# Routing terms and deviations in accumulator banks, paired edge clears, and a new order of all engines' work in an attention and conditional-convolution kernel

**Profiler page.** The page is one execution under the profiler, slowest core; times in us unless marked ns, Lnnn a source line. Parts: engine busy times, 40 slices in busy tenths (PEclk is TensorE's granted clock), DMA queues, the critical chain, the costliest instruction groups (busy, mean ns, idle before and its releaser), DMA issues.

```text
span 439.2 us, 8966 instructions
## 1 busy us (share of the span) xinstructions
PE 414.9 (94%) x2575; PEld 360.5 (82%) x2575; DVE 359.6 (82%) x778; ACT 303.1 (69%) x942; POOL 262.4 (60%) x245
## 2 busy tenths in 40 slices
PE   6888798999999999999999999999999999999987
PEld 5887687978888788979898888879798988778777
DVE  4574989798998989898989999898989798997540
ACT  2586685769695887868695959778686968654131
POOL 4646465749394957768494948576584849252330
PEclk8699998999999999999999999999999999999999
DMA  6420224324435151626253351606262422424331
GB/s 191 182 98 2 96 98 147 143 95 171 166 128 209 65 229 43 242 96 241 96 198 140 126 208 57 261 16 239 95 239 96 180 108 96 193 96 193 142 147 48
DMA packets 19078, 61.64 MB, mean 140 GB/s; under 512 B 3025, under 2 KB 4321, under 8 KB 19041
## 3 DMA queue, kind: packets, MB, share of 16 engines
q1 hardware_dynamic: 19040, 61.21, 37.0%
HBM read 19.29 MB, written 8.39 MB: 63 GB/s over the span
## 4 chain that ended last, share of the span: by engine, by line
PE 42%; DVE 22%; issue 16%; ACT 13%; POOL 3%; DMA 3%; DVEq 1%; ACTq 0%; SPq 0%
PE ps_conv L1357 15%; PE ps_y L1289 6%; PE ps_att L1257 5%; DVE w_full L1089 4%; ACT expert_raw L694 4%; DVE q_exp L912 3%; DMA xa<-in_x_dram 3%; DVE route_terms L1043 3%; PE ps_y L1279 3%; POOL w_lo L544 2%; ACT qk L608 2%; ACT squares L581 2%; PE ps_qkv L1238 2%; ACT x_hi L598 2%; PE ps_qkv L1239 2%
## 5 line engine op out<-in xcount | busy, mean ns | idle before, releaser
L608 ACT ACTIVATE qk<-ps_qkv,scale 128x256 f32<-128x256 f32 x128 | 54.3, 470 | 8.0 <-PE ps_qkv L1240 4.3
L700 ACT ACTIVATE w_hi<-w_full 128x1152 fp32r<-128x1152 f32 x16 | 18.7, 1168 | 54.7 <-DVE w_full L1095 54.7
L551 POOL TENSOR_TENSOR left_hi<-zeros 128x32 fp32r<-128x32 f32 x16 | 8.5, 529 | 79.8 <-DMA right_lo<-img_lo 79.8
L544 POOL TENSOR_TENSOR w_lo<-w_full,w_hi 128x1152 fp32r<-128x1152 f32 x16 | 42.7, 2670 | 12.9 <-ACT w_hi L700 8.0
L499 POOL TENSOR_TENSOR x_lo<-x,x_hi 128x1024 fp32r<-128x1024 f32 x16 | 38.4, 2397 | 14.1 <-ACT x_hi L598 14.1
L1238 PE MATMUL ps_qkv<-wqk_hi,x_hi 128*128 128x256 f32 x128 | 41.5, 324 | 1.8 <-ACT qk L608 1.8
L525 POOL TENSOR_TENSOR scale<-ssq,minus_half 128x8 f32<-128x8 f32 x16 | 26.2, 1638 | 28.4 <-DVE ssq L970 28.4
L667 ACT ACTIVATE y_scaled<-ps_y 128x128 f32<-128x128 f32 x128 | 33.3, 292 | 12.0 <-PE ps_y L1289 12.0
L1357 PE MATMUL ps_conv<-img_hi,w_hi 128*128 128x512 f32 (+1 forms) x96 | 37.4, 404 | 3.7 <-POOL w_lo L544 2.1
L1357 PE MATMUL ps_conv<-left_lo,w_hi 128*128 128x512 f32 (+2 forms) x96 | 40.6, 424 | 0.0
L1357 PE MATMUL ps_conv<-right_hi,w_hi 128*128 128x512 f32 (+2 forms) x96 | 38.0, 397 | 0.0
(11 more groups left out here) (176 smaller groups left out, 1342.5 us busy)
## 6 DMA issues: line engine op xcount, KB each, us to landing
xa<-in_x_dram SPq DMA_DIRECT2D x16, 512.0 KB, 4.0
xb<-in_x_dram SPq DMA_DIRECT2D x16, 512.0 KB, 4.7
left_hi<-img_hi SPq DMA_DIRECT2D x16, 511.5 KB, 3.0
right_hi<-img_hi SPq DMA_DIRECT2D x16, 511.5 KB, 4.1
left_lo<-img_lo SPq DMA_DIRECT2D x16, 511.5 KB, 2.9
right_lo<-img_lo SPq DMA_DIRECT2D x16, 511.5 KB, 3.7
out_dram<-expert_raw SPq DMA_DIRECT2D x15, 512.0 KB, 2.9
expert_raw<-_conv_expert_weight_dram SPq DMA_DIRECT2D x1, 1728.0 KB, 9.1
```

The costliest lines, as they stand in the source:

```text
L544: nc.gpsimd.tensor_tensor(w_lo[p][:, :, :].rearrange("p t o -> p (t o)"), w_full[:, :], w_hi[p][:, :, :].bitcast(F32).rearrange("p t o -> ...
L608: nc.scalar.activation(qk[:, t, :], ps_qkv[t % 2][:, 0:QK], ACT.Copy, scale=scale1[:, t:t + 1]).then_inc(qkv_done, 1)
```

**Starting point.**

| | us |
|---|---|
| median of 3 runs | 441.21 |
| lowest, highest | 437.83, 441.52 |
| the profiled execution | 440.93 |
| its span in the trace | 439.2 |
| TensorE busy | 414.9 (94%) |
| VectorE busy | 359.6 (82%) |
| ScalarE busy | 303.1 (69%) |
| GpSimd busy | 262.4 (60%) |

**Computes.**

```python
def _gn(v, G=32, eps=1e-05): ...            # group norm over (4 channels, H, W)
def attention(x, g1, w_qkv, mem_kv, w_out, b_out, g2):      # b, c, h, w = 16, 128, 32, 32
    qkv = jnp.einsum('oc,bchw->bohw', w_qkv, _rmsnorm(x, g1)).reshape(b, 3, 4, 32, h * w)
    q, k, v = (qkv[:, 0], qkv[:, 1], qkv[:, 2])
    k = jnp.concatenate([mk, k], axis=-1); v = jnp.concatenate([mv, v], axis=-1)   # 4 memory columns
    q = jax.nn.softmax(q, axis=-2) * 32 ** (-0.5)
    k = jax.nn.softmax(k, axis=-1)
    context = jnp.einsum('bhdn,bhen->bhde', k, v)
    out = jnp.einsum('bhde,bhdn->bhen', context, q).reshape(b, 128, h, w)
    return _rmsnorm(jnp.einsum('oc,bchw->bohw', w_out, out) + b_out[None, :, None, None], g2)
def cond_conv(x, expert_weight, rconv_w, rconv_b, fc_w, fc_b):
    pooled = x.reshape(b, c, 4, h // 4, 4, w // 4).mean(axis=(3, 5))
    y = jax.nn.relu(jnp.einsum('bcij,rc->brij', pooled, rconv_w) + rconv_b[None, :, None, None])
    y = jax.nn.relu(y.reshape(b, -1) @ fc_w.T + fc_b).reshape(b, 3, c)
    w = jnp.einsum('bkc,kocij->bocij', jax.nn.sigmoid(y), expert_weight)     # a 3x3 filter of each image
    return jax.vmap(_conv_per_sample)(x, w)                                  # padding 1
x = x + attention(_gn(x), ...)
x = x + cond_conv(_gn(x), ...)
```

**Modification.** The sum of routing product and bias (`route_y`), and the squared deviations (`dev_sq`), are written into a PSUM bank and read from there, no longer from SBUF. The differences from the group mean are taken from the bank of the means, so they don't need its negated copy first. The next means in that bank wait for the routing sums. The shifted high and low images lie side by side in one tile, and GpSimd clears the edge of both in one operation, two operations instead of four. The lists of a step on GpSimd, ScalarE, VectorE and TensorE are put in another order; on TensorE the second half of the image transposes is parted from the first, and the convolution's 54 products are dealt out anew. What is left out here moves the same tiles to other columns, or adapts the views of the shifted images.

```diff
--- before.py
+++ after.py
...
@@ -110,7 +110,6 @@
         nmean = [sb(f"nmean{p}", [128, 2]) for p in range(2)]
         gmean2 = [sb(f"gmean2_{p}", [128, 1]) for p in range(2)]
         dev = sb("dev", [128, 2])
-        dev_sq = sb("dev_sq", [128, 2])
         spread = sb("spread", [128, 2])
         gvar = sb("gvar", [128, 2])
         rstd = [sb(f"rstd{p}", [128, 2]) for p in range(2)]
@@ -160,7 +159,6 @@
         pooled = sb("pooled", [128, SP * SP])
         pooled_c = sb("pooled_c", [128, SP * SP])
         route_prod = sb("route_prod", [128, RC, SP * SP])
-        route_y = sb("route_y", [128, RF + 1])
         route_terms = sb("route_terms", [128, K, RF + 1])
         route_sum = sb("route_sum", [128, K])
         route_zr = sb("route_zr", [128, K])
@@ -176,10 +174,10 @@
         img_lo = [sb(f"img_lo{p}", [128, H, W], F32R) for p in range(2)]
 
 
-        left_hi = [sb(f"left_hi{p}", [128, H, W], F32R) for p in range(2)]
-        left_lo = [sb(f"left_lo{p}", [128, H, W], F32R) for p in range(2)]
-        right_hi = [sb(f"right_hi{p}", [128, H, W], F32R) for p in range(2)]
-        right_lo = [sb(f"right_lo{p}", [128, H, W], F32R) for p in range(2)]
+        left = [sb(f"left{p}", [128, 2, H, W], F32R) for p in range(2)]
+        right = [sb(f"right{p}", [128, 2, H, W], F32R) for p in range(2)]
+        left_hi, left_lo = ([left[p][:, k, :, :] for p in range(2)] for k in range(2))
+        right_hi, right_lo = ([right[p][:, k, :, :] for p in range(2)] for k in range(2))
 
 
         spare = expert_raw[:, :, :].rearrange("o k f -> o (k f)")
@@ -192,6 +190,10 @@
         ps_y = psum("ps_y", [128, 1024])
         ps_att = psum("ps_att", [128, 512])
         ps_stat = psum("ps_stat", [128, 512])
+        dev_sq = ps_stat[:, 4:6]
+
+
+        route_y = ps_stat[:, 0:RF + 1]
 
 
         consts_loaded = sem("consts_loaded")
...
@@ -547,16 +548,16 @@
 
             def image_edges(b, p):
                 pool.wait_ge(shifted[p], 32 * (b - p) + 64)
-                for img, column in ((left_hi, 0), (left_lo, 0), (right_hi, W - 1), (right_lo, W - 1)):
-                    last = nc.gpsimd.tensor_tensor(img[p][:, :, column:column + 1], zeros[:, :].unsqueeze(2), zeros[:, :].unsqueeze(2), ALU.add)
-                last.then_inc(edges_done, 1)
+                blank = zeros[:, :].rearrange("p (k h w) -> p k h w", k=2, w=1)
+                nc.gpsimd.tensor_tensor(left[p][:, :, :, 0:1], blank, blank, ALU.add)
+                nc.gpsimd.tensor_tensor(right[p][:, :, :, W - 1:W], blank, blank, ALU.add).then_inc(edges_done, 1)
 
             def step(t, p):
                 do(rms1, t, p, 3)
                 do(routing_products, t, p, 5)
-                do(x_scale, t, p, 3)
                 turn(inverse_deviations, t, p, 2)
                 do(gn1_shift, t, p, 2)
+                do(x_scale, t, p, 3)
                 do(normalise1, t, p, 2)
                 do(rms2, t, p, 4)
                 do(image_edges, t, p, 5)
@@ -728,39 +729,39 @@
                 do(filters_first, t, p, 4)
                 do(qkv_evacuate, t, p, 2, 6)
                 do(qkv_evacuate, t, p, 2, 7)
-                do(results, t, p, 5, 0)
                 once(expert_evacuate, t, 2, 0)
                 once(expert_evacuate, t, 2, 1)
-                once(expert_evacuate, t, 2, 2)
-                once(expert_evacuate, t, 2, 3)
                 once(expert_evacuate, t, 3, 6)
                 once(expert_evacuate, t, 3, 7)
+                do(high1, t, p, 1)
+                do(results, t, p, 5, 0)
+                once(expert_evacuate, t, 2, 2)
                 do(filters_high, t, p, 4)
+                do(squares1, t, p, 1, 0)
+                once(expert_evacuate, t, 2, 3)
                 do(q_exponent, t, p, 2)
-                do(high1, t, p, 1)
-                do(squares1, t, p, 1, 0)
-                do(memory_factor, t, p, 2)
+                once(memory_weights, t, 1)
                 do(k_exponent, t, p, 2)
                 do(squares1, t, p, 1, 1)
                 do(x_copy, t, p, 1, 0)
                 do(results, t, p, 5, 1)
-                once(expert_evacuate, t, 2, 4)
-                once(expert_evacuate, t, 2, 5)
-                once(memory_weights, t, 1)
+                do(x_copy, t, p, 1, 1)
+                do(memory_factor, t, p, 2)
                 do(k_x_evacuate, t, p, 2)
+                do(x_k_evacuate, t, p, 2)
                 do(k_denominator, t, p, 2)
-                do(x_copy, t, p, 1, 1)
-                do(x_k_evacuate, t, p, 2)
-                once(expert_evacuate, t, 3, 8)
                 do(q_evacuate, t, p, 2, 0)
                 do(qkv_evacuate, t, p, 1, 0)
                 do(qkv_evacuate, t, p, 1, 1)
                 do(q_evacuate, t, p, 2, 1)
+                once(expert_evacuate, t, 2, 4)
+                do(qkv_evacuate, t, p, 1, 2)
+                do(gn2_mean, t, p, 3)
                 do(image_high, t, p, 3)
-                do(gn2_mean, t, p, 3)
-                do(qkv_evacuate, t, p, 1, 2)
+                once(expert_evacuate, t, 2, 5)
                 do(qkv_evacuate, t, p, 1, 3)
                 do(squares2, t, p, 2)
+                once(expert_evacuate, t, 3, 8)
 
             run_steps(act, step)
 
...
@@ -824,9 +825,11 @@
                 v.tensor_scalar(nmean[p][:, c], ps_stat[:, c], -1.0, None, ALU.mult).then_inc(nmean_done, 1)
 
             def differences(j, p):
-                dve.wait_ge(nmean_done, j + 1)
+                dve.wait_ge(gmean_ps, j + 1)
+                if past(j, 1):
+                    dve.wait_ge(dev_sq_done, j)
                 c = columns(j)
-                v.tensor_tensor(dev[:, c], meanvar[:, c, 0], nmean[p][:, c], ALU.add).then_inc(dev_done, 1)
+                v.tensor_tensor(dev[:, c], meanvar[:, c, 0], ps_stat[:, c], ALU.subtract).then_inc(dev_done, 1)
 
             def squared_differences(j, p):
                 dve.wait_ge(dev_done, j + 1)
@@ -1029,6 +1032,8 @@
                 dve.wait_ge(route_y_ps, b + 1)
                 if past(b, 1):
                     dve.wait_ge(route_sum_done, b)
+                if not past(b, 1):
+                    v.memset(route_y[:, RF:RF + 1], 1.0)
                 v.tensor_tensor(route_y[:, 0:RF].rearrange("p (r s) -> p r s", s=SP * SP),
                                 ps_stat[:, 0:RF].rearrange("p (r s) -> p r s", s=SP * SP),
                                 rconv_bias[:, :].unsqueeze(2).to_broadcast((128, RC, SP * SP)), ALU.add).then_inc(route_y_done, 1)
@@ -1040,7 +1045,7 @@
                     dve.wait_ge(route_sum_done, b)
                     dve.wait_ge(route_zr_done, b)
                 for k in range(K):
-                    last = v.scalar_tensor_tensor(route_terms[:, k, :], route_y[:, :], 0.0, fc[:, k, :], ALU.max, ALU.mult,
+                    last = v.scalar_tensor_tensor(route_terms[:, k, :], route_y, 0.0, fc[:, k, :], ALU.max, ALU.mult,
                                                   accum_out=route_sum[:, k:k + 1])
                 last.then_inc(route_sum_done, 1)
 
@@ -1105,39 +1110,39 @@
                 do(residual1, t, p, 3)
                 do(gn2_stats, t, p, 3)
                 do(rms1, t, p, 1)
+                once(memory_keys, t, 1)
                 do(gn2_aggregate, t, p, 3)
                 do(gn2_pool, t, p, 3)
+                turn(differences, t, p, 0)
+                do(k_sums, t, p, 2)
                 turn(means, t, p, 0)
-                do(k_sums, t, p, 2)
-                turn(differences, t, p, 0)
+                turn(squared_differences, t, p, 0)
                 do(memory_scale, t, p, 2)
-                turn(squared_differences, t, p, 0)
+                do(context_mask, t, p, 2)
+                turn(spreads, t, p, 0)
+                do(mix_start, t, p, 2)
                 do(gn2_centre, t, p, 3)
-                turn(spreads, t, p, 0)
-                once(memory_keys, t, 1)
-                do(context_mask, t, p, 2)
-                do(mix_start, t, p, 2)
+                do(mix_evacuate, t, p, 2)
                 turn(variances, t, p, 0)
-                do(mix_evacuate, t, p, 2)
-                once(constants, t, 0)
                 do(gn1_stats, t, p, -1)
-                once(memory_context, t, 1)
                 do(route_bias, t, p, 3)
                 do(route_sums, t, p, 3)
+                once(memory_context, t, 1)
                 do(route_relu, t, p, 3)
+                once(constants, t, 0)
                 do(rms2_mean, t, p, 2)
+                do(gn1_aggregate, t, p, -1)
                 do(gate_sum, t, p, 3)
                 do(gate_reciprocal, t, p, 3)
+                once(memory_mix, t, 1)
                 do(gate_scale, t, p, 3)
                 do(image_low, t, p, 3)
-                do(gn1_aggregate, t, p, -1)
-                once(memory_mix, t, 1)
                 do(filters_second, t, p, 3)
                 do(k_halves, t, p, 1)
                 do(filters_third, t, p, 3)
-                do(q_maximum, t, p, 1)
```

(121 more changed lines are left out.)

1 line of the change is left out of this document (removed).

**Forecast.** TensorE was taken to set the time once the convolution runs. Gains of 1 + 1.5 + 1.2 + 1, nearly 5 us, less something for new waits, gave 437 us as likeliest, range 430.5 to 444.

**After the run.** The kernel now needs 2.8% less time.

The changed kernel takes 427.67 us (median; 427.29 to 428.4), the kernel before 440.84 us in the same comparison: a ratio of 0.9717, 95% interval 0.9691 to 0.9743. The profiled span fell from 439.2 to 426.7 us.

| | before | after | difference |
|---|---|---|---|
| start to the 4th mark, us | 95.92 | 91.17 | -4.75 |
| 4th to 16th mark, us | 287.50 | 280.23 | -7.27 |
| distance of two marks there, mean, us | 23.96 | 23.35 | -0.61 |
| 16th mark to the end, us | 55.78 | 55.28 | -0.50 |
| VectorE busy, us | 359.6 | 346.2 | -13.4 |

What follows compares the result with a forecast made beforehand.

Steps and rivals of the forecast that it cites:

- so fewer waits can give only about 1 us in the whole middle: Middle steps: TensorE is busy nearly throughout and its number of products stays, so fewer waits give only about 1 us.
- Filters and images ready earlier: Shorter side work readies them half a microsecond to 1.3 us earlier; TensorE seldom waits for them, so only both ends count.
- Terms read from accumulator banks cost VectorE about what they cost now, and it is not the limit.: VectorE's terms: reading them from accumulator banks costs about the same as now, and VectorE does not limit the kernel.
- One bubble of about 0.1 us fewer: some 1.5 us over 15 steps.: TensorE's steps: about six groups of transposes and plain products between rounded ones instead of seven, giving some 1.5 us.
- The start, "may return 1 us": Before the first convolution TensorE lacks 14 us in 74.80 us; new places of key contexts and routing may return 1 us.
- The end, "about 1.2 us": Last image's routing product stands behind about 17 convolution products instead of 22, taking up most of a 1.37 us gap.
- The way to slower: Later second-half image transposes delay ScalarE ahead of key-context eviction: 0.5 us TensorE waiting in 16 steps, 449 us; slower 0.20.

**Why the prediction was wrong.**

The prediction had the direction right and the size wrong: it expected 437 us, in a range of 430.5 to 444, and the kernel takes 427.67 us. Of the 12.5 us that the profiled span fell by, 7.3 us were won between the 4th and the 16th step, 4.75 us before, and 0.5 us behind.

**The main cause.** The step was set by a loop: routing product, VectorE's passes and filters, key maxima, scaled outputs, output transposes on TensorE, and TensorE's list up to the next routing product. VectorE's part took longer than it had to, because operations with both inputs in SBUF ran into GpSimd's work: the first of its three routing passes took 0.66 us in most steps, and 0.42 us with GpSimd idle. The change puts the routing sum into a PSUM bank, and so takes it out of this collision. With the routing sum alone put back into SBUF, and the rest of the change kept, the kernel took 438.09 us, 10.4 us more than the changed one: the first routing pass then took about 1.24 us instead of 0.43 us, and a step 24.10 instead of 23.35 us. With the sum in SBUF and seven eighths of GpSimd's scaling left out, so that it was idle during the passes, the pass took 0.43 us and the kernel 427.57 us. So the bank is what lets the new order pay. Of the 0.63 us by which the loop became shorter, the leg over VectorE gave 0.31 us, 0.24 us of it in this one pass. The leg along TensorE's list gave 0.32 us; by the traces nearly all of it is waits for filters and key exponents that went, which no run takes out one by one. The new orders without the new operations gained nothing (441.35 us against 440.89 us before); the operations without the new orders gained 1.0% (435.25 us), both together 2.8%.

The Trainium skill, SBUF — State Buffer, sections "Who interferes with whom" and "SBUF: two separate sides", states that a VectorE instruction with two SBUF inputs contends with a GpSimd instruction that reads SBUF, and that the later of the two blocks until the first finishes. The traces agree: with the sum in SBUF, the pass that started at 276.25 us, 0.23 us behind a GpSimd operation, took 1.24 us and ended 0.27 us behind that operation's end, where a pass alone takes 0.43 us; and from the bank it took 0.43 us with the same operation running. In the kernel before, the pass that took 0.66 us ended 0.26 us behind the operation beside it.

**TensorE busy 95.71 of 96.30 us, "so fewer waits can give only about 1 us in the whole middle".** This step failed. The middle gave 7.3 us. The busy share can't show it, since a convolution product is shown busy for about 0.39 us and its successor follows after 0.23 us. The starts show it: before, TensorE began the key-maxima transpose and the output transposes 0.05 to 0.08 us after VectorE's results, step after step, and so stood ready for them. It was coupled to VectorE, which is 86.35 us busy in those 96.30 us and looks far from the limit, but stands waiting for the routing product once in most steps. The Trainium skill, Perfetto Trace Analysis, section "Identifying the Most-Contended Engine", says that the busy share of the matmuls is a poor measure of how near a kernel is to its limit, as they are pipelined, and that the share of the weight loads, with that of the peak arithmetic, serves better. The traces agree on the two busy shares: over four steps the matmul share went from 99.4% (95.71 of 96.30 us) to 99.8% (93.39 of 93.60 us), while that of the weight loads, with the same work, went from 85.9% (82.69 us) to 88.4% (82.72 us).

**Filters and images ready earlier, "but TensorE seldom waits for them; it counts only at both ends".** This step failed too. Before, the first convolution product of a new image started 0.05 to 0.30 us after GpSimd's low part of its filters in all ten middle steps. Its distance to the product ahead was 0.51 us on average over nine steps, against 0.30 us where it did not wait; for the products on ScalarE's key exponents it was 0.32 against 0.22 us. That makes about 0.2 and 0.1 us a step, an estimate from these distances, and so nearly all of the 0.32 us that the leg along TensorE's list won. In the changed kernel filters and exponents are ready 0.47 us or more ahead.

**"Terms read from accumulator banks cost VectorE about what they cost now, and it is not the limit."** This step failed in both halves. A pass that nothing disturbs does cost the same from either place, 0.42 us from SBUF and 0.43 us from the bank, but the first one was disturbed. The mean routing pass fell from 488 to 423 ns under the order of before, and in the new order it would have been 642 ns from SBUF. And VectorE is on the loop: with the sum in SBUF its leg is 0.82 us longer, and the distance from one step to the next 0.75 us.

**"One bubble of about 0.1 us fewer: some 1.5 us over 15 steps."** The bubble was there: the changes to transposes and plain products fell from seven to six a step, and the first product after one has 0.30 us to its follower instead of 0.22 us. But that is 0.08 us of the 0.61 us that a step won. The leg from the output transposes to the routing product, which won 0.32 us, has the same changes and the same 23 rounded products in both kernels, so it won nothing by bubbles. The new lists of TensorE and VectorE pay only together, which no term of the sum had: with TensorE's list of before in the changed kernel this leg took 10.81 instead of 10.49 us, since TensorE then waited for VectorE's spread in every step; with VectorE's list of before it took 10.81 us too, since TensorE waited for the context and the mixing matrix.

**The start, "may return 1 us".** It was 4.75 us. With the operations alone the 4th key-maxima transpose came at 92.05 us, 3.87 us earlier than before, but that execution had a granted clock of 1.00 over the first 72.20 us, where the kernel before had 0.93; so the clock has a share in it. With TensorE's old list in the changed kernel nothing was left of the gain (95.98 us), at the same 0.95 as the changed kernel. One collision of the same kind stood in the chain of waits before: the one-column sum of deviation and variance took 1.82 us, as long as GpSimd's scaling beside it, and in the kernel with the operations alone 0.16 us, but there the start of the mixing matrix, the next to fall beside the scaling, took 1.76 us. Which share of the start hangs on which part of the change, and which on the clock, stays open.

**The end, "about 1.2 us" from the earlier routing product of the last image.** The mechanism held: the gap of 1.37 us ahead of the last filters shrank to 0.19 us. From the 16th key-maxima transpose to the end the kernel won 0.5 us in all.

**The way to slower** that was feared, ScalarE late because half of the image transposes come later, didn't come: the key exponents were ready about 0.8 us before TensorE used them in the middle steps, where before it took them up within 0.05 to 0.44 us.

**What to carry to other kernels.**

Before a full engine's busy share is taken as its limit, compare where its products start with where their inputs end: starts that follow a result by the same few hundredths of a microsecond in every step, here 0.05 to 0.08 us, point to waits, though the page shows none. Where two engines each wait for the other once a step, the step is the sum of two legs, and an operation on the less busy engine counts: here 0.8 us more in one pass made the step 0.75 us longer. A reordering of GpSimd and VectorE should be judged together with the places of their operands: here the same order was worth nothing with the old operations and 7.6 us with the new ones, mostly by one tensor's move from SBUF to PSUM.

**What the runs showed of the hardware that was not expected.**

The collision goes the other way too. In the changed kernel GpSimd's low part of the filters takes 3471 ns on average instead of 2670 ns, since it now starts beside a VectorE subtraction with two SBUF inputs. In the timeline of the changed kernel:

```profile
278.17 1.22 DVE L915 TENSOR_TENSOR q_exp<-qk,q_max 128x1024 f32<-128x1024 f32 x1
278.42 3.48 POOL L545 TENSOR_TENSOR w_lo<-w_full,w_hi 128x1152 fp32r<-128x1152 f32 x1 [0.76 <-ACT w_hi L701]
```

It costs nothing there: this filter part ends at 281.90, and the first convolution product that needs it starts at 282.44. In the changed kernel with VectorE's list of before, where it starts behind that subtraction, it takes 2661 ns on average.

Of the edge clears the four took 1.55 us of GpSimd's time in a step (529, 422, 309 and 285 ns on average), and the two of double size take 0.63 us (312 and 314 ns). Joining alone doesn't explain this: many of the four took only about 0.25 us each, and with the operations alone, all orders as before, the second of the two took 977 ns on average. So the order has its share here too.
